# Maximum pass in tiles of 64 queries of two heads, with the queries stored 64x8

## What was changed

A tile of the maximum pass now has 64 queries of both heads of a pair on its 128 partitions, and keys in steps of 64 up to the diagonal. `MAX_STEPS` gives the tiles of each step as (tile, first pair, number of pairs); several pairs of short tiles share a bank. The mask is a product of 64 rows for a whole bank. The queries of a head are stored as 64 rows of 8, so query 64t + q is at 8q + t; the rope writes them so, and both passes read them with a stride of 8 elements of bf16. Row maxima go from `mpart` to HBM in the order in which they lie, 8 values a piece, and the turn and its copy are gone. There are 44 jobs per batch as before.

```diff
+QH = 64
+MAX_STEPS = (((7, 0, 1), (5, 0, 1), (0, 0, 4)), ((7, 1, 1), (4, 0, 1), (4, 1, 1)), ((7, 2, 1), (4, 2, 1), (4, 3, 1)),
+             ((7, 3, 1), (6, 0, 1)), ((6, 1, 1), (5, 1, 1), (5, 2, 1)), ((3, 0, 2), (3, 2, 2)),
+             ((6, 2, 1), (5, 3, 1), (2, 0, 2)), ((1, 0, 4), (6, 3, 1), (2, 2, 2)))
+MAX_FIRST = (0, 3, 6, 9, 11, 14, 16, 19)
...
-        Qt = sb("Qt", [P, 2, 2, PAIRS, T], BF16)
+        Qt = sb("Qt", [P, 2, PAIRS, 2 * T], BF16)
...
-                sp.dma_start(m_scr[hf].rearrange("m hh j t -> (m hh j) t"), mrow[:, :]).then_inc(s["mrow_out"], 16)
+                sp.dma_start(m_scr[hf].rearrange("m j (p t) -> p (m j) t", p=P), mpart[:, hf].rearrange("p m j t -> p (m j) t"))\
+                    .then_inc(s["max_out"], 16)
...
-                    w = P * (qt + 1)
-                    for e, g in enumerate(heads):
-                        pe.matmul(bank[:, e * w:e * w + w], Qt[0:TROWS, par, g % 2, g // 2, P * qt:P * qt + P],
-                                  Kt[0:TROWS, par, g // 2, 0:w], start=True, stop=False)
-                        mm = pe.matmul(bank[:, e * w + w - P:e * w + w], identb[:, :], causal[:, :], start=False, stop=True)
-                    mm.then_inc(s["job_ps"], 1)
-
-            def turn_max(b, hf):
...
+                    w = QH * (t + 1)
+                    for e in range(pairs):
+                        j = 4 * (h // 8) + first + e
+                        queries = Qt[0:TROWS, par, j, :].rearrange("p (q t) -> p t q", t=2 * T // P)[:, t, :]
+                        pe.matmul(bank[:, e * w:e * w + w], queries, Kt[0:TROWS, par, j, 0:w], start=(e == 0), stop=False)
+                    ends = bank[:, 0:pairs * w].rearrange("p (e n) -> p e n", e=pairs)[:, :, w - QH:w]
+                    pe.matmul(ends, masks[:, 1:3, :].rearrange("p a q -> p (a q)"), masks[:, 0:1, :].to_broadcast([QH, pairs, QH]),
+                              start=False, stop=True).then_inc(s["job_ps"], 1)
...
-                    return pe.matmul(o, Kt[0:K, par, j, P * kt:P * kt + P], Qt[0:K, par, head, j, P * kt:T], start=True, stop=True)
+                    queries = Qt[0:K, par, j, T * head:T * head + T].rearrange("p (q t) -> p t q", q=QH)[:, 2 * kt:, :]
+                    return pe.matmul(o, Kt[0:K, par, j, P * kt:P * kt + P], queries, start=True, stop=True)
...
-                dve.scalar_tensor_tensor(rope[:, n, :], MISC[PROJ_BANK[n]], bq4[:, n:n + 1], cf["cos" if n % 2 == 0 else "sin"],
-                                         ALU.add, ALU.mult).then_inc(s["rope_sb"], 1)
+                o, src, table = rope[:, n, :], MISC[PROJ_BANK[n]], cf["cos" if n % 2 == 0 else "sin"]
+                if n < 2:
+                    o = o.rearrange("p (q t) -> p t q", q=QH)
+                    src, table = [v.rearrange("p (t q) -> p t q", q=QH) for v in (src, table)]
+                dve.scalar_tensor_tensor(o, src, bq4[:, n:n + 1], table, ALU.add, ALU.mult).then_inc(s["rope_sb"], 1)
...
-                c.link(dve.tensor_copy(hi, m))
-                c.step(dve.tensor_tensor(lo, m, hi, ALU.subtract))
+                c.link(dve.tensor_reduce(mpart[:, hf, 0], nmx[:, hf].unsqueeze(3), axis=AX_X, op=ALU.max))
+                c.step(dve.tensor_tensor(mpart[:, hf, 1], nmx[:, hf], mpart[:, hf, 0], ALU.subtract))
```

More of the change, by code:

```diff
@@ L52 @@
 VALUE_STEPS = (7, 10, 14)
-JOBS4 = 11
-NJ = JOBS4 * H // 4
+QH = 64
[3 more added lines that the diff above has]
+MAX_FIRST = (0, 3, 6, 9, 11, 14, 16, 19)
+NJ = 44
 CH = 256
@@ L104, in adaln_moe_block @@
         identb = sb("identb", [P, P], BF16)
-        causal = sb("causal", [P, P], BF16)
+        masks = sb("masks", [QH, 3, QH], BF16)
         sameb = sb("sameb", [P, P], BF16)
@@ L133, in adaln_moe_block @@
         parts = sb("parts", [P, 2, 3, T], BF16)
-        Qt = sb("Qt", [P, 2, 2, PAIRS, T], BF16)
+        Qt = sb("Qt", [P, 2, PAIRS, 2 * T], BF16)
         Kt = sb("Kt", [P, 2, PAIRS, T], BF16)
         V = sb("V", [P, 2, QT * H, 32])
-        nmx = sb("nmx", [P, 2, QT, 8])
-        mpart = sb("mpart", [P, 2, QT, MROWS, 8], BF16)
-        mrow = sb("mrow", [2 * 8, T], BF16)
+        nmx = sb("nmx", [P, 2, 4, 8])
+        mpart = sb("mpart", [P, 2, MROWS, 4, 8], BF16)
         PT = sb("PT", [P, 4, 2, PTW])
@@ L175, in adaln_moe_block @@
         ACC2 = PTf[:, 0:NB * T].rearrange("p (b n) -> p b n", b=NB)
-        Qf = Qt[:, 0].rearrange("p h j t -> p (h j t)").bitcast(F32)
+        Qf = Qt[:, 0].rearrange("p j t -> p (j t)").bitcast(F32)
         iota = Qf[:, 0:CAP]
@@ L183, in adaln_moe_block @@
         fnm = Qf[:, 1700:1700 + QT * NB]
-        Q1 = Qt[:, 1].rearrange("p h j t -> p (h j t)").bitcast(F32)
+        Q1 = Qt[:, 1].rearrange("p j t -> p (j t)").bitcast(F32)
         sgnR, magR, gbb = [Q1[:, NB * D * n:NB * D * (n + 1)].rearrange("p (b n) -> p b n", b=NB) for n in range(3)]
@@ L218, in adaln_moe_block @@
         PROJ_BANK, X_BANK, V_BANK, H2_BANK, ROUTE_BANK, OUT_BANK, ATT_BANK = (1, 1, 0, 0), 1, 0, 1, 1, 0, 0
-        PV_BANK, MAX_BANK = (1, 0, 1, 0), (1, 0)
+        PV_BANK = (1, 0, 1, 0)
         qk_scr = nc.dram_tensor("qk_scr", [2, 2, 2, TERMS, 64, T], BF16).ap()
-        m_scr = nc.dram_tensor("m_scr", [2, MROWS, 2, 4, T], BF16).ap()
+        m_scr = nc.dram_tensor("m_scr", [2, MROWS, 4, 2 * T], BF16).ap()
         den_scr = nc.dram_tensor("den_scr", [4, GROUPS, T], F32).ap()
@@ L231, in adaln_moe_block @@
             statA rstdA xnA rsA_steps hT_ps hT_sb proj_ps rope_sb ropesum r1_sb part1 part2 parts_sb
-            parts_out fill0 fill1 v_ps v_sb job_ps job_free msplit mT_ps mrow_sb mrow_out m_in0 m_in1
+            parts_out fill0 fill1 v_ps v_sb job_ps job_free msplit max_out m_in0 m_in1
             score_ps score_free masked pv_ps Y_sb den_out den_in rden_sb rden_out rb_in yn_sb
@@ L257, in _ @@
             for tile, name in ((wq4[:, :, :], "wq4"), (bq4[:, :], "bq4"), (wv[:, :], "wvT"), (identb[:, :], "identb"),
-                               (causal[:, :], "causal"), (sameb[:, :], "sameb"), (boc[:, :], "bo"), (wr[:, :], "wr")):
+                               (masks[:, :, :], "causal"), (sameb[:, :], "sameb"), (boc[:, :], "bo"), (wr[:, :], "wr")):
                 sp.dma_start(tile, d[name]).then_inc(s["w_in"], 16)
@@ L287, in fill @@
                     src = [qk_scr[par, t, hh].rearrange("s (f j) t -> (s f) j t", j=PAIRS)[:, js] for t in range(2)]
-                    sp.dma_start(Qt[hh:TROWS:2, par, hh, js, :], src[0]).then_inc(s[f"fill{hf}"], 16)
+                    sp.dma_start(Qt[hh:TROWS:2, par, js, T * hh:T * hh + T], src[0]).then_inc(s[f"fill{hf}"], 16)
                     sp.dma_start(Kt[hh:TROWS:2, par, js, :], src[1]).then_inc(s[f"fill{hf}"], 16)
             def max_out(b, hf):
-                wait("mrow_sb", 2 * b + hf + 1)
+                wait("msplit", 4 * b + 2 * hf + 2)
                 if not isinstance(b, int) or b > 0:
                     wait(f"m_in{hf}", 16 * b)
-                sp.dma_start(m_scr[hf].rearrange("m hh j t -> (m hh j) t"), mrow[:, :]).then_inc(s["mrow_out"], 16)
+                sp.dma_start(m_scr[hf].rearrange("m j (p t) -> p (m j) t", p=P), mpart[:, hf].rearrange("p m j t -> p (m j) t"))\
+                    .then_inc(s["max_out"], 16)
             def max_rows(b, par, hf):
-                wait("mrow_out", 16 * (2 * b + hf + 1))
-                sp.dma_start(Qt[TROWS:TROWS + MROWS, par, :, 4 * hf:4 * hf + 4, :], m_scr[hf]).then_inc(s[f"m_in{hf}"], 16)
+                wait("max_out", 16 * (2 * b + hf + 1))
+                sp.dma_start(Qt[TROWS:TROWS + MROWS, par, 4 * hf:4 * hf + 4, :], m_scr[hf]).then_inc(s[f"m_in{hf}"], 16)
             def den_in(sl, par):
@@ L463, in max_scores @@
                     pe.wait_ge(s[f"fill{h // 8}"], 64 * b + 64)
[L464 to L471, removed]
+                for k, (t, first, pairs) in list(enumerate(MAX_STEPS[h % 8]))[some]:
+                    n = NJ // 2 * (h // 8) + MAX_FIRST[h % 8] + k
                     bank = S[:, EXP_BANKS + n % MAX_BANKS, :]
@@ L587, in _ @@
                     mod_rows(2)
-                if h == 9:
-                    turn_max(0, 0)
             pe.wait_ge(s["modR_sb"], 9)
@@ L611, in body @@
                         values(i - 1, 1 - par, 3)
-                    if t == 4:
-                        turn_max(i, 1)
                     if a and t in PROJ_STEPS:
@@ L623, in body @@
                         project_out(i, 1 - par)
-                    if m and t == 13:
-                        turn_max(i + 1, 0)
                     if t == 13:
@@ L736, in part2 @@
                 act.activation(parts[:, t, 1, :], rope[:, 2 * t + 1, :], ACT.Copy).then_inc(s["part2"], 1)
[L738 to L742, removed]
             def exps(b, h):
@@ L802, in _ @@
             mod_rows(2)
-            max_rows(0, 0)
             act.wait_ge(s["mod_steps"], 7)
@@ L815, in body @@
                         values(i - 1, 1 - par, 3)
[L816 to L819, removed]
                     if a and t in (8, 11):
@@ L951, in _ @@
```

(25 more changed lines are left out.)

## What the kernel has to compute

```python
def _L0_attn_ref(x, Wq, bq, Wk, bk, Wv, bv, Wo, bo):
    ...
    q = x @ Wq.T + bq
    k = x @ Wk.T + bk
    v = x @ Wv.T + bv
    ...                                  # split in 16 heads of 8
    q = apply_rope(q)
    k = apply_rope(k)
    att = jnp.einsum('bhqd,bhkd->bhqk', q, k) / math.sqrt(hd)
    mask = jnp.tril(jnp.ones((t, t), dtype=bool))
    att = jnp.where(mask[None, None, :, :], att, -jnp.inf)
    att = jax.nn.softmax(att, axis=-1)
    y = jnp.einsum('bhqk,bhkd->bhqd', att, v)
    y = y.transpose(0, 2, 1, 3).reshape(b, t, d)
    return y @ Wo.T + bo
```

## The kernel as it stood

| | |
|---|---|
| time, median of 3 runs | 718.0 us (717.44 to 718.69) |
| profiled execution | 716.79 us |
| its span | 715.0 us |
| PE busy | 505.2 us (71%), 3745 matmuls |
| PEld busy | 301.6 us (42%) |
| DVE busy | 470.2 us (66%) |
| ACT busy | 286.0 us (40%) |
| POOL busy | 388.5 us (54%) |
| L477, products of the maximum pass | x512, 128.0 us |
| L479, mask products | x512, 99.1 us |
| L498, products of the score pass | x512, 94.8 us |
| L1178, row maxima on VectorE | x352, 205.4 us |

### Profiler output for the unedited kernel

How to read it: one execution, slowest core, us unless ns; L and a number is a source line. 1 busy time by engine, 2 the same in 40 slices (tenths; PEclk the granted TensorE clock), 3 DMA queues, 4 the chain that set the end, 5 groups by cost and what they waited for, 6 DMA issues and landing times.

```text
span 715.0 us, 12924 instructions
## 1 busy us (share of the span) xinstructions
PE 505.2 (71%) x3745; PEld 301.6 (42%) x3745; DVE 470.2 (66%) x1239; ACT 286.0 (40%) x509; POOL 388.5 (54%) x516
## 2 busy tenths in 40 slices
PE   1637979898998989989989886320023998987500
PEld 1213535555555546555545432110011666766400
DVE  6669556877788797688875702568775564551177
ACT  1520636665665656656665653010000232222223
POOL 4480246484375763756645563179006577777544
PEclk9979989999999999999999998565555999999955
DMA  7067712414425144251340010501001222222544
GB/s 210 15 181 193 226 44 62 139 25 94 118 46 152 20 93 122 43 146 33 70 141 8 22 19 20 135 15 7 0 0 35 69 80 75 82 78 82 155 121 118
DMA packets 68718, 58.93 MB, mean 82 GB/s; under 512 B 14132, under 2 KB 62004, under 8 KB 68340
## 3 DMA queue, kind: packets, MB, share of 16 engines
q1 hardware_dynamic: 65592, 51.71, 28.2%
q0 software_dynamic: 3072, 6.49, 3.1%
HBM read 32.12 MB, written 26.06 MB: 81 GB/s over the span
## 4 chain that ended last, share of the span: by engine, by line
PE 47%; DVE 16%; issue 12%; DMA 8%; POOL 8%; SPq 6%; ACT 2%; DVEq 1%; POOLq 0%; ACTq 0%
PE S L523 9%; PE S L477 8%; PE S L498 7%; PE S L532 5%; PE S L452 4%; PE S L479 3%; PE S L699 3%; POOL PT L1048 2%; DVE rope L1363 2%; PE S L690 2%; POOL acc_scr L1056 2%; SPq L275 2%; SPq L363 2%; DMA den_scr<-Y 1%; DMA RB<-rden_scr 1%
## 5 line engine op out<-in xcount | busy, mean ns | idle before, releaser
L1178 DVE TENSOR_REDUCE nmx<-S 128x1 f32<-128x512 f32 (+3 forms) x352 | 205.4, 631 | 69.1 <-PE S L479 66.8
L754 ACT ACTIVATE PT<-S 128x512 f32<-128x512 f32 x320 | 169.0, 598 | 67.3 <-PE S L498 67.1
L920 POOL TENSOR_SCALAR_AFFINE_SELECT PT<-PT 128x256 f32<-128x256 f32 x256 | 95.2, 410 | 129.4 <-ACT PT L754 129.4
L477 PE MATMUL S<-Kt,Qt 96*128 96x512 bf16 (+3 forms) x512 | 128.0, 310 | 24.8 <-DVE nmx L1178 12.7
L498 PE MATMUL S<-Qt,Kt 98*128 98x512 bf16 (+3 forms) x512 | 94.8, 304 | 15.2 <-issue 6.8
L479 PE MATMUL S<-causal,identb 128*128 128x128 bf16 x512 | 99.1, 224 | 0.0
L1048 POOL DMA_INDIRECT PT<-h_scr,Qt x48 | 50.4, 1050 | 58.4 <-issue 51.9
L523 PE MATMUL S<-PT,V 128*32 128x512 f32 (+3 forms) x1056 | 79.6, 443 | 3.0 <-POOL PT L920 3.0
L477 PEld LDWEIGHTS S<-Kt,Qt 96*128 96x128 bf16 x512 | 51.1, 100 | 69.0 <-DVE nmx L1178 27.8
L498 PEld LDWEIGHTS S<-Qt,Kt 98*128 98x128 bf16 x512 | 43.1, 100 | 51.9 <-ACT PT L754 16.7
L1056 POOL DMA_INDIRECT acc_scr<-PT,Qt x48 | 49.8, 1038 | 19.4 <-issue 13.4
(11 more groups left out here) (184 smaller groups left out, 714.9 us busy)
## 6 DMA issues: line engine op xcount, KB each, us to landing
qk_scr<-parts SPq DMA_DIRECT2D x32, 192.0 KB, 2.8
Qt<-qk_scr SPq DMA_DIRECT2D x32, 192.0 KB, 3.2
Kt<-qk_scr SPq DMA_DIRECT2D x32, 192.0 KB, 3.5
qk_scr<-parts SPq DMA_DIRECT2D x32, 128.0 KB, 2.8
acc_scr<-RB SPq DMA_DIRECT2D x16, 256.0 KB, 3.7
V<-in_w SPq DMA_DIRECT2D x16, 256.0 KB, 3.1
RB<-rden_scr SPq DMA_DIRECT2D x36, 64.0 KB
h_scr<-h SPq DMA_DIRECT2D x9, 256.0 KB, 3.6
```

The source lines that it names most:

```text
L477: pe.matmul(bank[:, e * w:e * w + w], Qt[0:TROWS, par, g % 2, g // 2, P * qt:P * qt + P], Kt[0:TROWS, par, g // 2, 0:w], start=True, stop= ...
L754: act.activation(o, bank if k < 2 else bank.rearrange("p (h n) -> p h n", h=2), ACT.Exp, scale=SCALE)\
L920: pool.affine_select(out=blocks, in_=blocks, compare_op=ALU.is_ge, fill=0.0, base=0, pattern=[[0, 2], [1, P]], channel_multiplier=-1).then ...
L1178: dve.tensor_reduce(nmx[:, hf, qt, o + 1 - heads:o + 1], S[:, EXP_BANKS + n % MAX_BANKS, 0:heads * w].rearrange("p (e n) -> p e n", e=head ...
```

## On the chip

New time over old: 1.524, so slower.

| | before | after |
|---|---|---|
| time, median | 717.8 us (717.4 to 718.7) | 1095.8 us (1088.0 to 1098.0) |
| ratio, 95% interval | | 1.524 (1.517 to 1.532) |
| profiled execution, its span | 716.8 us, 715.0 us | 1098.0 us, 1096.2 us |
| granted clock over the span | 0.868 | 0.671 |

The changed kernel is 378 us slower, 47 us for each of the eight batches in the mean. The page after, parts 2 and 5: busy tenths in 40 slices, then groups with out<-in, count, busy us, mean ns and idle before.

What follows compares the result with a forecast made beforehand. TensorE was taken as the limit. A strided-read price of 70 us less 24 saved gave 762 us, no price 695; with the price held somewhat likelier, the forecast was 752 us, range 692 to 775.

Steps and rivals of the forecast that it cites:

- TensorE bounds the loop, so its work counts nearly whole: Attention loop: TensorE is busy 41.7 of a batch's 44 us, VectorE 37.3, so changes to TensorE's work count nearly whole.
- the 24 us: Maximum pass: fewer product columns, cheaper mask products and no turns of the maxima save 3.4 us a batch, some 24 in all.
- The price of the strided read, two columns' time per element or none: Score products' moving side: either 8.8 us more per batch, 762 us in all, or no cost, 695 us (chance 0.42).
- 70 were put in: Score products: the added time over eight batches, in us, if every strided element costs two columns' time.
- its 8.8 us per batch: Score products: their time on the chain before the change, from 0.66 and 0.44 us per head as the forecast read it.
- Left out of the sum, at nothing: TensorE's clock: Attention loop: the forecast had no term for a change of TensorE's clock.
- 44 mask products per batch, with half the columns in all, take half the time: Maximum pass: 64 mask products at 3.8 us a batch become 44 with half the columns in all, 1.9 us.
- Weight loads lengthen but mostly hide: Strided weights of the maximum pass: loads would lengthen but are mostly hidden behind products; no separate size given.
- this transfer has steps of slack: Maxima's transfer to HBM in 16-byte pieces: it has several steps of slack; no time was put on it.

## Afterwards

### Why the prediction was wrong

The forecast was 752 us (692 to 775), slower; it was slower, but 1095.8 us, 344 us over the forecast and far outside the range.

- **TensorE bounds the loop, so its work counts nearly whole: right for what was added.** It is busy in all of the changed kernel's loop. What was saved on it counted only in part, as the point on the 24 us below shows.
- **The price of the strided read, two columns' time per element or none: this step failed.** It was a guess without a row behind it, and the range held nothing above it. The main cause of the loss is the read of the queries every 16 bytes as the moving side of the score products. The trace shows 1.8 ns a column where 0.43 was the price before, a factor of four. That is 3.6 us more per pair of heads (2.81 and 1.91 us against 0.66 and 0.44), 29 us per batch and 230 in all, where 70 were put in. (The forecast's 0.66 and 0.44 us "per head" hold for a pair of heads; its 8.8 us per batch is right.) With that read alone put back side by side the changed kernel took 758.6 us, 337 less; put alone into the kernel before, it took that one from 718.3 to 1008.2 us. The direction of the forecast came out for the reason that it gave, a price of the strided read; the size did not.
- **Left out of the sum, at nothing: TensorE's clock.** The granted clock in the loop fell from 0.98 to 0.64, though TensorE never rested. In the kernel before, score products issued four times side by side, which kept TensorE nearly as long and as busy, left it at 0.99 over the loop and took 894.3 us; the strided ones, at 0.75, took 1008.2. So some 100 us of the strided read's cost are other products run in part at the low level of 1.2 GHz. The Trainium skill, page "TensorE: Matmul & The Clock Gate", Part 1, has the clock follow how busy the array has been; in these traces the profile's busy share of 100% did not keep it up.
- **44 mask products per batch, with half the columns in all, take half the time: wrong.** They have 64 rows between products of 96 and 98. With both reads side by side each held the chain for 0.13 us, where one of 128 rows and 128 columns held 0.06 before, and the product behind it for 0.10 us longer. Filled with zeros to 128 rows, it held 0.03 us, the half that was forecast, and the kernel went from 751.2 to 705.7 us. The Trainium skill, page "TensorEngine Tiling (Array Packing)", Key Properties, says that changing the tiling mode drains TensorE. The two products that each lengthen agree with that; no run here shows that a drain is what costs the time.
- **Weight loads lengthen but mostly hide: right.** Those of the maximum pass went from 100 to 153 ns in the mean, and reading them side by side, after the score products were, gave 7 us.
- **24 us are saved by fewer columns, a cheaper mask and no turn of the maxima: half right.** With both reads side by side and the mask at 128 rows the kernel is 11 us faster than the one before (ratio 0.983, 0.980 to 0.987). The forecast's own 3.4 us a batch make 27 over eight batches, and 718 plus 70 less 24 is 764 and not 762; neither slip matters beside the rest. In that kernel a good part of the chain runs over SyncE's queue and the transfers; the maxima's 16-byte pieces, which land in 3.1 us instead of 1.4, are on it with 6%. So the statement that this transfer has steps of slack doesn't hold there. Whether that wait, the rope's strided writes or something else keeps the other half stays open.
- **The page on the stride.** The Trainium skill, page "SBUF — State Buffer", in the note on cachelines under the DMA port swizzle, calls strides of up to 8 bf16 free. Here 4 elements cost twice and 8 four times the packed price, so the measurement decides against it for TensorE's moving side; the same note's two hits on a line don't suffice either, since 8 bytes give two and cost double.

### What to carry to other kernels

Keep the moving side of bf16 products side by side, and put a stride, if a layout needs one, on the engine that writes the tile once rather than on TensorE, which reads it again and again (no run here tried such a layout). When TensorE bounds a kernel, price a change of its operands by a measured row of that very form of operand, and where there is none, measure one product before building on it; the range has to cover what is unknown. When a helper product has 64 rows and its neighbours more, fill it up with rows of zeros (here to 128), and look at the granted clock beside the busy share.

### What the runs showed of the hardware

- The moving side in bf16, K of 98 rows: 0.43 ns a column side by side at the high clock, 0.89 every 8 bytes, 1.8 every 16 bytes, this last the same at both levels of the clock (2.81 us for 1,536 columns at 1.00 and at 0.50).
- TensorE's clock can be low while the profile shows it busy all the time: 0.64 and 0.75 over the loops of the two kernels with the 16-byte read, 0.96 to 0.99 over those without it.
- A product of 64 rows among products of 96 and 98 costs about 0.23 us of TensorE's time for 64 columns, 0.10 of it in the product behind; with 128 rows it costs 0.03 us.
- A store of bf16 maxima to HBM in 1,024 pieces of 16 bytes landed in a median of 3.0 us, one of 16 rows of 1 KB in 1.4 us.
- The rope's instruction on VectorE (128x512 in f32) took a median of 742 ns and 751 at most; in the kernel of 705.7 us, where half of these instructions write with a stride of 32 bytes, the median was 940 and the longest 1,153.
